# Ranks of a batch in four pieces, 71 expert tiles for 72, and a third set of banks for the closing products

### Which function is being tuned?

```python
xn = _layernorm(x)
# attention: q, k of 2 x 8 heads of 32, v of 8 heads
scores = jnp.einsum('bhqd,bhkd->bhqk', q, k) / math.sqrt(dh)
attn = jax.nn.softmax(scores + causal, axis=-1)
attn = attn[:, :nh] - attn[:, nh:] * lmbda
out = jnp.einsum('bhqk,bhkd->bhqd', attn, v)
# o = out, RMS-normalised in groups of 4, times (1 - L_INIT)
s = jnp.einsum('bsd,od->bso', o, wo)
# experts
logits = h @ router_weight.T + router_bias
top_vals, top_idx = jax.lax.top_k(logits, TOP_K)      # 2 of 8
top_w = jax.nn.softmax(top_vals, axis=-1)
gate_up = jnp.einsum('th,ehj->etj', h, gate_up_proj) + gate_up_proj_bias[:, None, :]
act = (jnp.clip(up, -LIMIT, LIMIT) + 1.0) * glu       # glu of jnp.minimum(gate, LIMIT)
expert_out = jnp.einsum('eti,eih->eth', act, down_proj) + down_proj_bias[:, None, :]
g = _silu(jnp.einsum('te,eth->th', scores, expert_out))
x = x + s * g
```

### What was edited?

The rank of batch b is cut into four parts, which run between the low parts of later chunks. For b = 0 and 1, parts 0 and 1 run after low parts 2 and 6 of the next batch's first chunk, and parts 2 and 3 after the same of its second. For b = 2 all four run in the first chunk of the last batch, after low parts 0, 2, 4 and 6. The last batch's rank runs as before. For this VectorE's loop over batches is unrolled. The experts run 71 tiles. The products of the closing rotate over three sets of banks, the turned rows have one set, and TensorE turns chunk c + 1 just ahead of the products of chunk c.

```diff
+FULL_TILES = SLOT_TILES - 1
...
-            RANK_OPS = 11
+
+            RANK_AFTER = {(b, h): {2: 2 * h, 6: 2 * h + 1} for b in range(1, B - 1) for h in range(2)}
+            RANK_AFTER[B - 1, 0] = {0: 0, 2: 1, 4: 2, 6: 3}
+            RANK_PARTS = 4
...
+                    def rank(b, part):
...
+                        if part == 0:
+                            dve.wait_ge(logits_ready, credited(b, 8, 7))
+                            then_ranked(nc.vector.tensor_tensor(c4, other, own, ALU.is_equal))
+                            then_ranked(nc.vector.tensor_tensor(c3, c3, before.rearrange("p e f -> p (e f)").unsqueeze(1)
+                                                                .broadcast_to([P, QT, E * E]), ALU.mult))
+                        if part == 1:
+                            then_ranked(nc.vector.tensor_reduce(ranks[:, 0], c4, AX.X, ALU.add))
+                            then_ranked(nc.vector.tensor_tensor(c4, other, own, ALU.is_gt))
+                        if part == 2:
+                            then_ranked(nc.vector.tensor_reduce(ranks[:, 1], c4, AX.X, ALU.add))
+                            then_ranked(nc.vector.tensor_tensor(ranks[:, 2], ranks[:, 0], ranks[:, 1], ALU.add))
+                            for k in range(TOP_K):
+                                then_ranked(nc.vector.tensor_scalar(chosen[:, k, tiles, :], ranks[:, 2], float(k), None,
+                                                                    ALU.is_equal))
+                        if part == 3:
+                            nc.vector.tensor_tensor(chosen_b[:, tiles, :], chosen[:, 0, tiles, :],
+                                                    chosen[:, 1, tiles, :], ALU.add).then_inc(chosen_ready, 1)
+                            for k in range(TOP_K):
+                                then_ranked(nc.vector.tensor_tensor(ck[:, k], chosen[:, k, tiles, :],
+                                                                    logits[:, tiles, :], ALU.mult))
+                            then_ranked(nc.vector.tensor_reduce(top[:, 0:2, tiles], ck, AX.X, ALU.add))
...
                             if then_normalise and i in NORMALISE_AFTER:
                                 (variance, inverse_deviation, normalise)[NORMALISE_AFTER.index(i)](b, h + 1)
+                            if i in RANK_AFTER.get((b, h), {}):
+                                rank(b - 1, RANK_AFTER[b, h][i])
...
-                    with dve.Fori(0, B - 1) as b:
+                    for b in range(B - 1):
                         for h in range(2):
                             low_parts(b, h, range(QKT), then_normalise=True)
                             add_bias(b, h, (0, 1))
                             low_rows(b, h + 1)
                             add_bias(b, h, (2, 3))
-                        rank(b)
...
-                    rank(B - 1)
+                    for part in range(RANK_PARTS):
+                        rank(B - 1, part)
...
-            tbank = [[bank[2][:, 0:CH], bank[2][:, CH:]], [bank6[:, 0:CH], bank7[:, 0:CH]]]
-            wbank = [[bank[i][:, 0:CH], bank[i][:, CH:]] for i in range(2)]
+            tbank = [bank[2][:, 0:CH], bank[2][:, CH:]]
+            wbank = [[bank[i][:, 0:CH], bank[i][:, CH:]] for i in range(2)] + [[bank6[:, 0:CH], bank7[:, 0:CH]]]
+            W_SETS = len(wbank)
...
-                    for n in range(SLOT_TILES):
-                        if n + AHEAD < SLOT_TILES:
+                    for n in range(FULL_TILES):
+                        if n + AHEAD < FULL_TILES:
...
-                    return not isinstance(it, int) or 0 <= 2 * it + n < SLOT_TILES
+                    return not isinstance(it, int) or 0 <= 2 * it + n < FULL_TILES
...
-                        pe.wait_ge(onT_ready, 2 * max(c - 1, 0))
+                        pe.wait_ge(onT_ready, 2 * c)
...
-                        if c >= 2:
-                            pe.wait_ge(gated, c - 1)
+                        if c >= W_SETS:
+                            pe.wait_ge(gated, c - W_SETS + 1)
...
-                    turn_norms(1)
                     for c in range(NCH):
+                        if c + 1 < NCH:
+                            turn_norms(c + 1)
                         project(c)
-                        if c + 2 < NCH:
-                            turn_norms(c + 2)
...
-                    turned_out(0)
-                    turned_out(1)
+                    for c in range(W_SETS):
+                        turned_out(c)
                     for c in range(NCH):
                         out_curve(c)
-                        if c + 2 < NCH:
-                            turned_out(c + 2)
+                        if c + W_SETS < NCH:
+                            turned_out(c + W_SETS)
```

More of the change, by code:

```diff
@@ L447, in low_rows, with then_ranked @@
                                                     ).then_inc(xnT_lo, 1)
[L449 to L457, removed]
+                    ranked = [0]
+                    def then_ranked(ins):
+                        ins.then_inc(rank_step, 1)
+                        ranked[0] += 1
+                        dve.wait_ge(rank_step, ranked[0])
+                    def rank(b, part):
                         tiles = bass.ds(b * QT, QT)
-                        dve.wait_ge(logits_ready, credited(b, 8, 7))
                         own = logits[:, tiles, :].unsqueeze(3).broadcast_to([P, QT, E, E])
@@ L464, in rank @@
                         c3 = cmp[:, 0:QT * E * E].rearrange("p (t k) -> p t k", t=QT)
[L465 to L476, removed]
@@ L477, in rank @@
-                        ck = cmp[:, 0:TOP_K * QT * E].rearrange("p (k t e) -> p k t e", k=TOP_K, e=E)
[L478 to L481, removed]
+                        ck = cmp[:, 0:TOP_K * QT * E].rearrange("p (k t e) -> p k t e", k=TOP_K, e=E)
@@ L1356, in _ @@
                     for u in range(2):
-                        sp.wait_ge(y_stored[u], 16 * (NIT3 + 1))
+                        sp.wait_ge(y_stored[u], 16 * ((FULL_TILES + 1 - u) // 2 + 1))
                     for c in range(NCH):
@@ L1391, in _ @@
                     for u in range(2):
-                        pool.wait_ge(y_stored[u], 16 * (NIT3 + 1))
+                        pool.wait_ge(y_stored[u], 16 * ((FULL_TILES + 1 - u) // 2 + 1))
                 def expert_loader(eng):
@@ L1506, in turn_norms @@
                                     of = VO[:, c // 2, c % 2 * CT + k * HT + t, i * P:(i + 1) * P]
-                                    last = nc.tensor.transpose(tbank[c % 2][k][:, n * P:(n + 1) * P], of, ident[:])
+                                    last = nc.tensor.transpose(tbank[k][:, n * P:(n + 1) * P], of, ident[:])
                             last.then_inc(on_turned, 1)
                     def project(c):
-                        if c >= 2:
-                            pe.wait_ge(gated, c - 1)
+                        if c >= W_SETS:
+                            pe.wait_ge(gated, c - W_SETS + 1)
                         for k in range(2):
@@ L1516, in project @@
                                 for i in range(HC):
-                                    last = nc.tensor.matmul(wbank[c % 2][k][:, t * D:(t + 1) * D],
+                                    last = nc.tensor.matmul(wbank[c % W_SETS][k][:, t * D:(t + 1) * D],
                                                             OnT[c % 2][:, k * HT + t, i, :], wo_sb[:, i, :],
@@ L1520, in project @@
                             last.then_inc(att_bank, 1)
-                    pe.wait_ge(y_ready, seen(NIT3 - 1, 1))
+                    pe.wait_ge(y_ready, seen((FULL_TILES - 1) // 2, (FULL_TILES - 1) % 2))
                     turn_norms(0)
-                    turn_norms(1)
                     for c in range(NCH):
+                        if c + 1 < NCH:
+                            turn_norms(c + 1)
                         project(c)
-                        if c + 2 < NCH:
-                            turn_norms(c + 2)
                 def rows_out(it, n):
@@ L1614, in turned_out @@
                             nc.scalar.copy(OnT[c % 2][:, k * HT:(k + 1) * HT].rearrange("p t c n -> p (t c n)"),
-                                           tbank[c % 2][k]).then_inc(onT_ready, 1)
+                                           tbank[k]).then_inc(onT_ready, 1)
                     def out_curve(c):
@@ L1740, in finish @@
                             last = nc.vector.tensor_tensor(
-                                part, part, wbank[c % 2][k].rearrange("p (t d) -> p t d", t=HT), ALU.mult)
+                                part, part, wbank[c % W_SETS][k].rearrange("p (t d) -> p t d", t=HT), ALU.mult)
                         last.then_inc(gated, 1)
```

### What did one profiled run look like?

One profiled execution on the slowest core, in us unless ns is written; L12 is line 12 of the kernel. 1 busy time (PEld: TensorE's weight loads), 2 busy tenths in 40 slices (PEclk: granted clock), 3 DMA queues, 4 the chain that ended last, 5 costly groups with the idle time before them and its releaser, 6 DMA issues.

```text
span 1017.5 us, 24241 instructions
## 1 busy us (share of the span) xinstructions
PE 907.4 (89%) x6626; PEld 642.1 (63%) x6626; DVE 891.1 (88%) x1748; ACT 768.8 (76%) x2015; POOL 286.3 (28%) x483
## 2 busy tenths in 40 slices
PE   4999985889989899998889888998879999999987
PEld 3877773666666666666666666666646666656676
DVE  5778777999999999999999999999848888878848
ACT  3544445999999999999999999999935555564443
POOL 3000001323332332343200000001146666657510
PEclk9999996999999999999999999999989999999989
DMA  6988977485667758576676647465013333333269
GB/s 210 326 294 293 313 274 195 99 188 144 141 157 168 152 129 191 132 151 147 132 119 110 139 92 146 92 140 108 6 53 106 115 122 110 110 94 114 79 209 308
DMA packets 89649, 157.81 MB, mean 155 GB/s; under 512 B 19612, under 2 KB 48796, under 8 KB 89564
## 3 DMA queue, kind: packets, MB, share of 16 engines
q1 hardware_dynamic: 80544, 137.56, 52.7%
q0 software_dynamic: 9056, 19.67, 6.4%
HBM read 104.70 MB, written 52.49 MB: 154 GB/s over the span
## 4 chain that ended last, share of the span: by engine, by line
PE 33%; DVE 22%; ACT 15%; issue 12%; DMA 1%; ACTq 1%; DVEq 0%; SPq 0%; POOL 0%; POOLq 0%
PE bank L1450 12%; DVE Pr_long L1231 7%; DVE nmax L1181 7%; PE bank L1476 6%; PE bank L1011 5%; ACT Pr_long L1114 5%; ACT Pr_short L1128 5%; DVE nmax L1199 4%; ACT AT L1141 4%; PE bank L1052 2%; PE bank L1517 2%; PE bank L1436 2%; PE bank L1463 1%; PE bank L1013 1%; DVE nmax L1193 1%
## 5 line engine op out<-in xcount | busy, mean ns | idle before, releaser
L1181 DVE TENSOR_REDUCE nmax<-bank 128x1 f32<-128x1024 f32 (+3 forms) x256 | 260.4, 1017 | 5.8 <-PE bank L1013 5.8
L1114 ACT ACTIVATE Pr_long<-bank,nmax 128x1024 f32<-128x1024 f32 (+3 forms) x256 | 252.1, 985 | 9.9 <-DVE nmax L1181 9.7
L1141 ACT COPY AT<-bank 128x512 f32<-128x512 f32 (+3 forms) x384 | 177.2, 493 | 3.8 <-PE bank L1052 1.8
L1011 PE MATMUL bank<-Ks_first,Qs_first 128*128 128x512 f32 (+3 forms) x384 | 123.3, 411 | 28.5 <-ACT Pr_short L1128 18.8
L882 POOL COPY VO<-Ob 128x64 f32 (+1 forms) x128 | 30.2, 236 | 412.8 <-ACT Ob L1150 412.5
L1128 ACT ACTIVATE Pr_short<-bank,nmax 128x128 f32<-128x128 f32 (+3 forms) x256 | 138.4, 541 | 10.0 <-DVE nmax L1199 2.3
L1052 PE MATMUL bank<-ident,Pr_long 128*128 128x128 f32 x832 | 127.5, 280 | 18.4 <-DVE Pr_long L1231 18.3
L1450 PE MATMUL bank<-gu_sb,xsT 128*128 x288 | 137.4, 601 | 3.1 <-ACT xsT L1539 2.1
L1231 DVE SCALAR_TENSOR_TENSOR Pr_long<-Pr_long,coef 128x1024 f32<-128x1024 f32 (+3 forms) x128 | 137.7, 1076 | 0.0
L1011 PE MATMUL bank<-Ks_second,Qs_second 128*128 128x512 f32 (+3 forms) x384 | 119.2, 399 | 20.5 <-ACT Pr_short L1128 20.4
L1013 PE MATMUL bank<-maskb,identb 128*128 128x128 bf16 x512 | 117.7, 233 | 0.0
(11 more groups left out here) (171 smaller groups left out, 1614.0 us busy)
## 6 DMA issues: line engine op xcount, KB each, us to landing
q_parts<-PARTS SPq DMA_DIRECT2D x32, 512.0 KB, 3.5
k_parts<-PARTS SPq DMA_DIRECT2D x32, 512.0 KB, 4.5
Qs_first<-q_parts SPq DMA_DIRECT2D x64, 256.0 KB
Ks_first<-k_parts SPq DMA_DIRECT2D x64, 256.0 KB
Qs_second<-q_parts SPq DMA_DIRECT2D x64, 256.0 KB
Ks_second<-k_parts SPq DMA_DIRECT2D x64, 256.0 KB
X<-x SPq DMA_DIRECT2D x8, 512.0 KB, 5.9
xn_dram<-XN SPq DMA_DIRECT2D x8, 512.0 KB, 6.6
```

What stands on the lines that cost most here:

```text
L1011: nc.tensor.matmul(at[:, c0:c1], Qs[head][:, m, q * P:(q + 1) * P], Ks[head][:, m, c0:c1], start=True, stop=(c1 < N))
L1114: nc.scalar.activation(long_probs(p)[:, m, 0:N], long_slot[m][:, 0:N], ACT.Exp, bias=nmax[:, 4 * p + m:4 * p + m + 1], scale=1.0, accum_ou ...
L1141: nc.scalar.copy(AT[u % 6][:, 0:w], tb[u % BANKS][:, 0:w]).then_inc(unit_out, 1)
L1181: nc.vector.tensor_reduce(nmax[:, 4 * p + m:4 * p + m + 1], long_slot[m][:, 0:N], AX.X, ALU.max, negate=True).then_inc(long_maxed, 1)
```

### What were the times without the change?

| | |
|---|---|
| median of 3 runs | 1027.17 us (1026.79 to 1027.37) |
| the profiled execution | 1019.26 us, span 1017.5 us |
| TensorE matmuls busy | 907.4 us, 89% |
| VectorE busy | 891.1 us, 88% |
| ScalarE busy | 768.8 us, 76% |
| GpSimd busy | 286.3 us, 28% |
| DMA | 157.81 MB, mean 155 GB/s |
| chain that ended last | TensorE 33%, VectorE 22%, ScalarE 15%, issue 12%, DMA 1% |

### Did it help?

Change in run time: -0.35%.

The changed kernel takes 1022.34 us (median of 20 runs) where the kernel before takes 1026.9 us (median of 20 runs); the ratio is 0.9965, with a 95% interval of 0.9951 to 0.9979. That is 3.6 us less (1026.9 x 0.0035), between 2.2 and 5.0 us; the two medians by themselves lie 4.6 us apart. The profiled execution took 1022.34 us, its span is 1020.6 us.

What follows compares the result with a forecast made beforehand. TensorE was taken to set the pace in the first stage, and was busy 221.53 of 230 us in the experts. Terms 5.5 + 3.2 + 1.2 = 9.9 us, cut to 9.2 for possible store waits, gave 1018.0 us, range 1014.5 to 1022.0.

Steps and rivals of the forecast that it cites:

- 5.5 us for the ranks in pieces: First stage: rank pieces of at most 1.4 us end TensorE's waits of about 2.5 us after each of three batches.
- 3.2 us for the expert tile: Expert stage: one tile fewer takes 3.2 us off, from 230 us over nearly 72 tiles, the last drain unchanged.
- 1.2 us for the closing: Closing: a third set of banks lets TensorE project chunk 2 during its 1.56 us gate wait; at most about 1.2 us.
- I take back all of 2 x 2.5 us: First stage, first two batches: rank pieces spread over two chunks fit VectorE's idle time, removing both 2.5 us waits.
- VectorE's mean idle time: First stage: the 7.4 us that VectorE idles in two chunks would take the rank pieces of a batch.
- Unrolling VectorE's loop: First stage: unrolling VectorE's instructions was priced at nothing.
- 0.5 us gained: First stage, third batch: all four pieces in one chunk, where the slack is half, so only 0.5 us counted.
- The way to the other side: First stage: pieces delay normalising and low rows; 17.1 us passed to TensorE, not 7.5, gives 1032.4 us; slower by over 0.2%: 0.03.

### Why was the prediction wrong?

The forecast was 1018.0 us (1014.5 to 1022.0), 9.2 us under the kernel before, from three terms: 5.5 us for the ranks in pieces, 3.2 us for the expert tile, 1.2 us for the closing. Measured: 3.6 us. The direction was right, and of the three terms only that of the tile came: the tile alone measured 3.0 us, the ranks alone 0.8 us, which the interval doesn't tell from nothing, and the closing alone no gain.

**Main cause of the measured gain: the tile that is no longer run.** Seventy-one tiles hold every chosen row: the 8192 rows fill 64 tiles, and the part-filled tiles of 8 experts add at most 7. With 71 tiles in place of 72 and nothing else changed, the kernel took 1028.25 us against 1031.21, a ratio of 0.9967 (0.9948 to 0.9986). A tile starts every 3.02 us in the steady part. The forecast divided 230 us by 72 tiles; that counts the stage's slower steps too, which is why it came to 3.2. The ranks alone measured 0.9992 (0.9975 to 1.001) and the closing alone 1.0008; the three ratios multiply to 0.9967, beside 0.9965 for the whole.

**Main cause of the missing gain: the pieces of the ranks stand ahead of other things that TensorE waits for.** The step that failed is "I take back all of 2 x 2.5 us", for the ranks of the first two batches: it asked only whether a piece is shorter than the slack of the four banks of projections. That held; TensorE doesn't wait for low parts any more. But a piece after low part 6 stands ahead of the bias on the router logits, and the values go through two other banks that only this bias sets free. In the two chunks that carry a rank TensorE now waits 1.37 and 0.88 us for it. From the first projection of one batch to that of the next, two chunks took 33.40 us (48.57 to 81.97), in place of 34.07 us (49.61 to 83.68), and the next two 33.46 us (to 115.43) in place of 33.93 us (to 117.61): 0.67 and 0.47 us gained, where 2.5 each were counted. VectorE's mean idle time, 7.4 us in two chunks, was no measure of the room: it idles 1.57 and 0.59 us ahead of the chunk's first low parts, but from 54.42 to 64.99 us, where the pieces, the normalising and the bias lie, its timeline shows no wait.

That comparison is with one trace of the old ranks. In three others TensorE's granted clock fell after the block's wait (0.72 of full over 6 us), and the two batches took 70.0 to 70.1 us in place of 68.0; with pieces it was 66.9 us in all four traces. So the pieces gained 1.1 us for the two batches in one trace and 3.1 to 3.2 us in three, 2.7 us on average where 5.0 were counted; the third batch, below, takes back 1.9 to 2.2 us. What is left, 0.5 to 0.8 us (an estimate from these differences), agrees with the 0.8 us of the kernel that had only the ranks in pieces. Unrolling VectorE's loop, priced at nothing, is part of those 0.8 us and was not measured by itself.

**The third batch's four pieces in one chunk cost more than the block they replace.** Forecast: 0.5 us gained, by giving this chunk half the slack of two. That chunk and the one after it, up to the last batch's second values, took 22.11 us (115.43 to 137.54), in place of 19.92 us (117.61 to 137.53). VectorE works there from 118.44 to 133.56 us without a wait. TensorE waits 1.31 us for normalised rows and 1.24 us for the bias, and right after these two waits its granted clock is 0.57 of full over 4 us, most of it at the 1.2 GHz level and not at 2.4 GHz: the product of the values takes 3.66 us in place of 1.95. With the third batch (number 2) alone ranked in one block again, the attention started at 159.97 us in place of 162.22, and at 160.13 in place of 162.03 when the rest of the change was in as well. So 1.9 to 2.3 us were lost to crowding in this one chunk (2.5 and 2.8 us when counted from the chunk's own first projection, whose start differs between the traces), and with the block the experts started 2.5 us earlier too (741.16 against 743.64 us, 741.39 against 743.96). In time this stayed under the scatter: 1.0003 (0.998 to 1.0025) and 0.9961 (0.9938 to 0.9985), so it is shown by the traces, one of each kernel, and not by the timed runs.

**The closing gained nothing, where 1.2 us were counted.** The wait of 1.56 us for the first gate did go. But with one set of turned rows, TensorE's second turn waits 2.02 us for ScalarE's copy of the first, which stands behind the load of the silu table (1.28 us); in the kernel before both turns ran without it. And ScalarE takes the copies three chunks ahead, so that a silu stands behind a copy that waits for TensorE. The Trainium skill, in "PSUM — Partial Sum Buffer", section "Engine vs sequencer instructions", says that ScalarE's and VectorE's queues are strictly first in, first out; the trace agrees, with silu waits of 0.40 and three times 0.65 us on VectorE. In the old closing VectorE waited 0.18 and 0.91 us for products, so with the whole change its waits moved from the products to the silu and grew, 2.35 us in place of 1.09, in a trace whose closing took 42.62 us. With the closing changed alone, it took 41.22 us (last tile's output to last addition) against 41.26 before, and the kernel 1030.41 us against 1029.62, a ratio of 1.0008 (0.9989 to 1.0027). With the copies only two chunks ahead the silu waits were gone, and the closing took 41.20 us: VectorE then waited 0.91 us for the last product, as before, in a trace whose first product took 4.88 us in place of 3.62. What that order gives when the clock holds stays open. No new closing came under 41.20 us, so the bound of 1.2 us was not passed; what failed was to take the whole bound as the gain, without following ScalarE.

**The base was a lucky execution.** The rows came from one execution of 1019.26 us. The expert stage differs between executions: 72 tiles took from 230.69 us (that trace) to 241.70 us in five traces of the same code. The terms were read from neighbouring rows and not from the whole, but two of these rows were small ones too: the clock held after each rank, and the wait for the first gate was 1.56 us, where three other traces of the old closing have 2.71 to 2.80 us.

The way to the other side, a kernel of 1032.4 us by passing all of the ranks on to TensorE, came near the mechanism that took the gain: pieces ahead of what TensorE needs next. For the third batch the normalised rows were such a thing, as it said; for the first two it was the bias on the router logits, which it didn't name. Its size was too large: 2.25 us of waits for each of the first two batches instead of 5.7.

### What carries over to other kernels?

When work is cut up and moved into an engine's gaps, list everything that stands behind each new place, not only the buffer whose wait is to go: here the piece cleared the projections' four banks and held up the two banks of the values. The room for it is the idle time ahead of the next thing that is due, not the mean idle time of the chunk, and a chunk that gets twice the pieces may cost more than one block did, as it did here (22.11 against 19.92 us). For effects below 0.3% in a kernel whose long stage scatters by 10 us, compare the start of the next stage in several traces, and time for the sum only.

### What did the runs show that was not expected?

The same block of a rank costs TensorE different amounts. In the profiled kernel before, the clock held after the wait, and 24 matmuls took two pieces of 3.04 us. In the other three traces with the old ranks it fell after the first two ranks. With the closing changed alone (timeline of TensorE; then a window: its length, busy time and instructions of PE, PEld, DVE, ACT and POOL, granted clock, DMA share, GB/s):

```profile
56.70 7.35 PE L700 MATMUL bank<-XNT_parts,wqk_parts 128*128 128x512 f32 x24 [2.26 <-DVE PARTS L488]
```

```profile
56.00:62.00 6.00, 5.30 (x16) 4.22 (x17) 5.65 (x20) 1.34 (x3) 0.00 (x0) 0.72 0.63 235
```

and the two chunks took 35.14 us (48.69 to 83.83) in place of 34.07. So the pieces save 1.4 to 1.7 us for a batch where the clock fell, and 0.5 to 0.7 us where it held. This goes with the start of the last four projections, at 148.20 and 148.43 us with all ranks in pieces, and at 148.20, 149.34, 149.18 and 149.85 us (mean 149.14) with the old ranks: 0.8 us gained on average, 0.2 us of which was there before the first rank, although the traces of the kernel before and of the change both have 148.20.

The length of the closing goes with the clock too. With the old closing it took 41.26 and 41.13 us where TensorE kept its clock after the wait for the gate, and 42.87 and 42.90 us in two traces where the product after that wait took 5.41 us in place of 3.72; a window around it in the kernel with only the ranks in pieces, where the granted clock is 0.83:

```profile
990.00:1000.00 10.00, 7.22 (x34) 5.93 (x32) 8.96 (x11) 4.93 (x9) 0.00 (x0) 0.83 1.10 348
```

With the new closing it took 41.22 us in the trace whose first product took 3.62 us, and 42.62 us in two whose first product took 5.16 and 5.31 us. With the copies two ahead it took 41.20 us although the first product took 4.88 us; one trace, so it is a hint only that the deep order of copies is what passes a slow start on. The Trainium skill, in "TensorE: Matmul & The Clock Gate", section "What's actually happening", says that the granted clock is either full or half, by how busy the engine has just been; the windows agree in that the fall comes after a wait, and these traces don't show why a wait of 2.3 us brings it in one execution and not in another.
